# One mixture-of-experts attention sublayer of a decoder: five blocks of work put into one, with a new order of the expert matrices

### Which function is being tuned?

```python
def _gating(hidden_states, sim_matrix, gates):
    ...
    logits = _normalize(flat, -1) @ _normalize(sim_matrix, 0) - jax.nn.sigmoid(gates)
    gated = jax.nn.relu(logits)
    mask = _ste(gated)
    inactive = jnp.sum(mask, axis=1) == 0
    _, fb_idx = jax.lax.top_k(logits, MIN_EXPERTS)
    ...
    masked_logits = jnp.where(mask > 0, gated, -jnp.inf)
    return jax.nn.softmax(masked_logits, axis=-1).reshape(b, t, -1)
rw = _gating(hidden_states, sim_matrix, gates)
q = jnp.einsum('bte,bted->btd', rw, jnp.einsum('btc,ecd->bted', hidden_states, q_proj))
k = jnp.einsum('bte,bted->btd', rw, jnp.einsum('btc,ecd->bted', hidden_states, k_proj))
v = jnp.einsum('bte,bted->btd', rw, jnp.einsum('btc,ecd->bted', hidden_states, v_proj))
scores = jnp.einsum('bqd,bkd->bqk', q, k) * scale
scores = jnp.where(causal, scores, -jnp.inf)
attn = jnp.einsum('bqk,bkd->bqd', jax.nn.softmax(scores, axis=-1), v)
mixed = attn[:, :, None, :] * rw[..., None]
return jnp.einsum('bted,edc->btc', mixed, o_proj)
# the caller: x = x + L0_ffn(layernorm(x)), and the next sublayer takes layernorm(x)
```

### What was edited?

The q, k and v matrices come with the expert as the innermost index of their columns (64 times 16 in place of 16 times 64), so that the sum over experts reads neighbouring elements. The low parts of q's and k's matrices are subtracted on DVE; v's stays on POOL, which begins it after the first multiplication by the gate. The router's products use PSUM banks 6 and 7, the jobs of q and k take banks 0 to 5 and those of v banks 0 to 3; the warming matmuls of the router are gone. All is one block: jobs 0 to 2 need no gate, the scores stand between jobs 9 and 10, and the division by the sum of exp is folded into the gates (`gate_inverse`). Mixing, transposes, output products, the add to x and the layernorm go tile by tile. The tiles for exp and for the transposed mixture lie in the arena where the q, k and v matrices were.

```diff
-                for j in range(2):
-                    pool.wait_ge(high_done, j + 1)
-                    pool.wait_ge(root_done, 2 + j)
-                    pool.tensor_tensor(wl[:, j, :], W["qkv"[j]], wh[:, j, :].bitcast(F32), ALU.subtract).then_inc(root_done, 1)
+                pool.wait_ge(high_done, 3)
+                pool.wait_ge(weighed_done, 1)
+                pool.tensor_tensor(wl[:, 2, :], W["v"], wh[:, 2, :].bitcast(F32), ALU.subtract).then_inc(values_low, 1)
+                roots(norm, pool)
...
             @block.scalar
             def _(act):
+                for j in range(2):
+                    act.activation(wh[:, j, :], W["qkv"[j]], ACT.Copy).then_inc(high_done, 1)
                 act.activation(sig[:, :], W["gates"], ACT.Sigmoid).then_inc(sig_done, 1)
-                for j in range(3):
-                    act.activation(wh[:, j, :], W["qkv"[j]], ACT.Copy).then_inc(high_done, 1)
+                act.activation(wh[:, 2, :], W["v"], ACT.Copy).then_inc(high_done, 1)
...
+                def job(n):
+                    t, j = jobs[n]
+                    if n >= 3:
+                        last = n - 3 if n < values_from else n - 2
+                        pe.wait_ge(weighed_done, 2 * (last + 1))
+                    if t == 0 and j < 2:
+                        pe.wait_ge(low_done, j + 1)
+                    if t == 0 and j == 2:
+                        pe.wait_ge(values_low, 1)
+                    for h in range(2):
...
+                def score(t):
+                    if t == 0:
+                        pe.wait_ge(rows_copied, 2)
+                    pe.matmul(net.psum[:, 4 + t, 0:span[t]], qk[:, 0, t * P:(t + 1) * P], qk[:, 1, 0:span[t]], start=True, stop=True)\
+                      .then_inc(scores_done, 1)
...
+                def turn_mixed(t):
+                    pe.wait_ge(mixed_done, t + 1)
+                    if t == 0:
+                        pe.wait_ge(max_done, NT)
+                    if t >= 2:
+                        pe.wait_ge(added, t - 1)
...
-                net.keep_warm(pe, 2 * WARM_ROUTER)
+                for n in range(6):
+                    job(n)
+                turn_rows(0)
+                for n in range(6, 9):
+                    job(n)
+                turn_rows(1)
+                job(9)
+                for t in range(NT):
+                    score(t)
+                job(10)
+                job(11)
+                turn(0)
+                turn(1)
+                weigh(0)
+                turn(2)
+                weigh(1)
+                turn_mixed(0)
+                turn(3)
+                weigh(2)
+                turn_mixed(1)
+                project(0)
+                weigh(3)
+                turn_mixed(2)
+                project(1)
+                turn_mixed(3)
+                project(2)
+                project(3)
+                turn_rest(norm, pe, 0)
...
+                def split(j):
+                    dve.wait_ge(high_done, j + 1)
+                    dve.tensor_tensor(wl[:, j, :], W["qkv"[j]], wh[:, j, :].bitcast(F32), ALU.subtract).then_inc(low_done, 1)
+
+                def weigh(n):
+                    t, j = jobs[n]
+                    for h in range(2):
+                        dve.wait_ge(product_done, 2 * n + h + 1)
+                        dve.tensor_tensor(weighed[:, n % 2, h * half:(h + 1) * half, :],
+                                          net.psum[:, 2 * slot(n) + h, :].rearrange("p (d e) -> p d e", e=MIX),
+                                          gate[:, t, :].unsqueeze(1).broadcast_to([P, half, MIX]), ALU.mult).then_inc(weighed_done, 1)
+                    dve.wait_ge(weighed_done, 2 * n + 2)
+                    dve.tensor_reduce(qkv[:, t, j, :], weighed[:, n % 2, :, :], AX.X, ALU.add).then_inc(summed_done, 1)
...
-                dve.tensor_scalar(siminv[:, :], net.psum[:, 0, 0:MIX], 1e-24, None, ALU.max).then_inc(floor_done, 1)
+                dve.tensor_scalar(siminv[:, :], net.psum[:, 6, 0:MIX], 1e-24, None, ALU.max).then_inc(floor_done, 1)
+                split(0)
                 dve.wait_ge(root_done, 2)
...
                 ins.then_inc(sim_done, 1)
+                split(1)
                 dve.wait_ge(raw_done, 1)
...
-                    dve.tensor_reduce(qkv[:, t, j, :], weighed[:, n % 2, :, :].rearrange("p e d -> p d e"), AX.X, ALU.add)\
-                       .then_inc(summed_done, 1)
...
-        add_output(net, x, [[(mixed_c[:, c, t * P:(t + 1) * P], W["o"][:, c * D:(c + 1) * D]) for c in range(8)] for t in range(NT)], norm)
+                for job in range(10):
+                    weigh(job)
+                for t in range(NT):
+                    maximum(t)
+                weigh(10)
+                weigh(11)
+                copy(0)
+                for t in range(NT):
+                    if t + 1 < NT:
+                        copy(t + 1)
+                    invert(t)
+                    if t == NT - 1:
+                        add(0)
+                    mix(t)
+                for t in range(1, NT):
+                    add(t)
...
-                       **{j: by_chunk(i[f"L0_ffn_{j}_proj"].transpose(1, 0, 2).reshape(D, MIX * MIXD)) for j in "qkv"},
+                       **{j: by_chunk(i[f"L0_ffn_{j}_proj"].transpose(1, 2, 0).reshape(D, MIX * MIXD)) for j in "qkv"},
```

More of the change, by code:

```diff
@@ L1049, in L0_ffn @@
 def L0_ffn(net, W, x, xn, xc, parts, norm, start, **_):
+    jobs = [(t, j) for j in range(3) for t in range(NT)]
+    half = MIXD // 2
+    span = [(t + 1) * P for t in range(NT)]
+    values_from = 2 * NT
     with ExitStack() as ctx:
[L1052 to L1055, removed]
+        sb = lambda name, shape, dt=F32: net.sbuf(name, shape, dt, ctx=ctx)
+        gate, qkv = sb("gate", [P, NT, MIX]), sb("qkv", [P, NT, 3, MIXD])
         wh, wl = (sb(f"qkv_{part}", [P, 3, 2 * MIX * MIXD], F32R) for part in ("high", "low"))
@@ L1065, in L0_ffn @@
         fb, fb2 = sb("fb", [P, NT, MIX]), sb("fb2", [P, NT, MIX])
+        weighed, qk = sb("weighed", [P, 2, MIXD, MIX]), sb("qk", [MIXD, 2, T])
+        nmax, total, inverse = sb("nmax", [P, NT]), sb("total", [P, NT]), sb("inverse", [P, NT])
+        gate_inverse, probs_t = sb("gate_inverse", [P, NT, MIX]), sb("probs_t", [P, 2, T])
+        probs, scores = (W[j].rearrange("p (t n) -> p t n", t=NT) for j in "qk")
+        mixed = weighed[:, :, :, :].rearrange("p i d e -> p i (d e)").rearrange("p i (e d) -> p i e d", d=MIXD)
+        mixed_c = [W[j].rearrange("p (c n) -> p c n", n=T) for j in "kv"]
         with net.block() as (block, sem):
@@ L1070, in L0_ffn, with slot, output @@
             floor_done, root_done = sem("sums of squares kept above zero"), sem("1/norms")
-            high_done = sem("high part of a matrix")
+            high_done, low_done, values_low = sem("high part of a matrix"), sem("low part of q's or k's matrix"), sem("low part of v's matrix")
+            product_done, weighed_done, summed_done = sem("products"), sem("weighed"), sem("summed")
+            rows_turned, rows_copied = sem("q or k transposed"), sem("q or k copied")
+            scores_done, max_done, probs_done = sem("scores"), sem("maximum"), sem("exp of a tile")
+            turned_done, copied_done, out_done = sem("exp transposed"), sem("transpose copied"), sem("p @ v")
+            mixed_done, mix_turned, mix_copied = sem("mixed"), sem("half a mixed tile transposed"), sem("half a mixed tile copied")
+            product_out, added = sem("output of a tile"), sem("output of a tile added to x")
+            open_norm(norm, sem, (0, 1, 2, 3))
+            def slot(n):
+                return n % 3 if n < values_from else (n - values_from) % 2
+            def output(t):
+                return net.psum[:, 4 + 2 * (t % 2), 0:D]
             @block.sync
@@ L1092, in _ @@
                 act.wait_ge(exped, 1)
                 act.activation(e[:, :, :], e[:, :, :], ACT.Exp).then_inc(exped, 1)
+                for j in range(2):
+                    act.wait_ge(rows_turned, j + 1)
+                    act.activation(qk[:, j, :], net.psum[0:MIXD, 6 + j, :], ACT.Copy, scale=MIXD ** -0.5 if j == 0 else 1.0).then_inc(rows_copied, 1)
+                for t in range(NT):
+                    act.wait_ge(max_done, t + 1)
+                    act.activation(probs[:, t, 0:span[t]], scores[:, t, 0:span[t]], ACT.Exp, bias=nmax[:, t:t + 1], scale=-1.0,
+                                   accum_out=total[:, t:t + 1]).then_inc(probs_done, 1)
@@ L1095, in _ @@
+                act.wait_ge(probs_done, NT)
+                for t in range(NT):
+                    for h in range(2):
+                        act.wait_ge(mix_turned, 2 * t + h + 1)
+                        act.activation(mixed_c[h][:, :, t * P:(t + 1) * P],
+                                       net.psum[:, 4 + 2 * (t % 2) + h, :].rearrange("p (c n) -> p c n", c=4), ACT.Copy).then_inc(mix_copied, 1)
+                copy_turned(norm, act)
             @block.tensor
             def _(pe):
```

(90 more changed lines are left out.)

1 line of the change is left out of this document (added).

### What did one profiled run look like?

How to read it: one execution, slowest core, us unless ns; L and a number is a source line. 1 busy time by engine, 2 the same in 40 slices (tenths; PEclk the granted TensorE clock), 3 DMA queues, 4 the chain that set the end, 5 groups by cost and what they waited for, 6 DMA issues and landing times. The chain is left out here.

```text
span 3994.0 us, 49105 instructions
## 1 busy us (share of the span) xinstructions
PE 3280.2 (82%) x18465; PEld 2136.6 (53%) x18465; DVE 1972.2 (49%) x4645; ACT 1238.0 (31%) x2331; POOL 434.1 (11%) x413
## 2 busy tenths in 40 slices
PE   4789799778879977887997788798595888888898
PEld 2365555536555544655454555544594555455555
DVE  3664546466455555645555654554112535344343
ACT  1513236241323524222343332243131313222132
POOL 1010101110010112001010200111102001010100
PEclk9989899888989988898998889899797998988999
DMA  4000100200010020001001000101684010201101
GB/s 176 14 12 15 77 11 1 92 14 14 22 68 11 1 92 14 14 22 68 11 25 68 14 14 26 64 11 35 228 306 164 20 71 9 90 9 55 44 28 68
DMA packets 53216, 209.36 MB, mean 52 GB/s; under 512 B 4976, under 2 KB 37616, under 8 KB 41328
## 3 DMA queue, kind: packets, MB, share of 16 engines
q1 hardware_dynamic: 48128, 198.85, 13.3%
q0 software_dynamic: 1536, 4.20, 0.3%
q10 hardware_dynamic: 3312, 3.02, 0.2%
HBM read 186.89 MB, written 19.16 MB: 52 GB/s over the span
## 5 line engine op out<-in xcount | busy, mean ns | idle before, releaser
L799 DVE TENSOR_REDUCE nmax<-psum 128x1 f32<-128x512 f32 (+3 forms) x768 | 391.4, 551 | 160.3 <-PE psum L673 127.8
L324 POOL TENSOR_TENSOR rstd<-rstd,consts 128x1 f32<-128x1 f32 x160 | 94.6, 599 | 2095.1 <-DVE rstd L285 2095.1
L108 PE MATMUL psum<-select 128*128 128x512 f32 x616 | 220.7, 482 | 48.6 <-PEq L120 48.6
L891 ACT ACTIVATE probs_odd<-psum 128x1024 f32<-128x1024 f32 x192 | 155.7, 811 | 262.9 <-PE psum L701 186.2
L668 PE MATMUL psum<-ks,qs 64*128 64x512 f32 (+3 forms) x768 | 173.7, 446 | 62.3 <-DVE nmax L799 60.7
L346 ACT ACTIVATE xc<-psum 128x256 f32<-128x256 f32 x144 | 55.5, 385 | 487.0 <-PE psum L331 486.8
L1731 ACT ACTIVATE exps<-exps,nmax 128x512 f32<-128x512 f32 x256 | 183.3, 716 | 71.4 <-DVE nmax L1677 70.9
L1677 DVE CUSTOM_DVE_ANT_0 exps<-psum,mrows 128x512 f32<-128x512 f32 x256 | 166.1, 689 | 67.8 <-PE psum L1624 64.6
L891 ACT ACTIVATE probs_even<-psum 128x1024 f32<-128x1024 f32 x192 | 153.7, 811 | 111.3 <-PE psum L701 76.0
L668 PEld LDWEIGHTS psum<-ks,qs 64*128 64x128 f32 x768 | 75.0, 187 | 202.3 <-DVE nmax L799 121.0
L696 PE MATMUL psum<-qs,ks 64*128 64x512 f32 (+3 forms) x768 | 163.7, 418 | 6.8 <-ACT ks L857 5.9
(11 more groups left out here) (395 smaller groups left out, 6922.0 us busy)
## 6 DMA issues: line engine op xcount, KB each, us to landing
arena<-in_w SPq DMA_DIRECT2D x23, 1028.0 KB, 5.1
arena<-in_w SPq DMA_DIRECT2D x23, 1024.0 KB, 6.1
arena<-in_pack_L_ffn SPq DMA_DIRECT2D x4, 5184.5 KB, 15.1
arena<-in_pack_L_xattn SPq DMA_DIRECT2D x4, 4744.0 KB, 14.9
arena<-in_pack_L_ffn SPq DMA_DIRECT2D x4, 4120.0 KB, 12.7
arena<-in_pack_L_attn SPq DMA_DIRECT2D x5, 2432.0 KB, 9.0
arena<-in_pack_L_attn SPq DMA_DIRECT2D x9, 1280.0 KB, 5.6
arena<-ternary SPq DMA_DIRECT2D x4, 2056.0 KB, 7.9
```

What stands on the lines that cost most here:

```text
L108: pe.matmul(self.psum[:, bank, :], self.select[:, 0, :], self.select[:, 0:BANK // P, :], start=True, stop=True)
L799: dve.tensor_reduce(nmax[:, p, qt, n % 2:n % 2 + 1], net.psum[:, bank_of(s), 0:w], AX.X, ALU.max, negate=True).then_inc(row_read, 1)
L891: act.activation(probs(n)[:, :, lo:T], net.psum[:, first:first + 2, lo:T], ACT.Exp, scale=scale).then_inc(probs_done, 1)
```

### How long did it take before?

| | |
|---|---|
| median of 3 runs | 3995.84 us (3993.62 to 4009.27) |
| span of the profiled execution | 3994.0 us |
| its busy shares | PE 82%, PEld 53%, DVE 49%, ACT 31%, POOL 11% |

### What was expected?

DVE paced the jobs at 3.3 us; PE would become the limit at 2.7 us. The gain was 25.7 us a sequence, four times, about 100 us, less 2 us a sequence for waits: 3903 us, between 3872 and 3935.

### Did it help?

The kernel now needs 2.4% less time.

The changed kernel took 3907.15 us (median of 4 runs, 3904.32 to 3911.67) against 4002.56 us (4 runs) for the kernel before, timed beside it: ratio 0.976, 95% interval 0.974 to 0.978. The span of the profiled execution fell from 3994.0 to 3902.7 us.

What follows compares the result with a forecast made beforehand.

Steps and rivals of the forecast that it cites:

- The sum over experts: Jobs, on DVE: reading neighbours, a sum of 1024 elements should take about 1.15 us, against 1.96 us strided.
- PE would then set the pace of the jobs: Jobs: with DVE at 2.5 us a job, PE becomes the limit at 2.7 us.
- The gate was to be ready 4 to 5 us earlier: Router: simn falls from 4.64 to some 0.4 us; with a quicker start of what follows, gate ready near 208.7.
- The last sum was to end at 243: End of the jobs on DVE: last product at 241, last sum at 243, against 254.7 before, 12 us less.
- PE was to begin them near 202: Start of the jobs: PE begins near 202, partly at the lower clock.
- did not stand idle for the gate: Start of the jobs: PE, beginning them near 202, does not wait for the gate.
- the transposes of q and k, put at 2 us: Jobs stretch on PE: 2 us for these transposes, counted toward the last product at 241.
- the scores, put at 2.5 us: Jobs stretch on PE: 2.5 us for the scores, counted toward the last product at 241.
- The tail from the last sum to the last output product: PE has some 22 us left (output 14, mixture transposes 4, attention 4); last output product near 265.5 against 291.2.
- Scores and exp are done by then: Tail: scores and exp are already finished when the last sum ends, at 243.
- Mixing is hidden behind products: Tail: mixing runs behind PE's products, leaving PE some 22 us of work.
- The way to the other side: Without warming matmuls PE stays at 1.2 GHz; jobs (33 us) and output products (14 us) double: 21 us lost a sequence, 4080 us.

### Why was the prediction right in its total and where its steps missed?

The forecast was 3903 us, between 3872 and 3935, with a chance of 0.94 of faster; the kernel took 3907.15 us against 4002.56. The main cause of the gain is that PE, the engine with the most work, now does work where it stood still before or ran warming matmuls, because the six old blocks are one (the title counts five) and because the sums slow DVE less. In the first sequence (one run of the sublayer, from the router's first operation on DVE to the last add to x: 100.4 us before, 77.5 after) PE's idle time fell from 23.9 to 11.3 us, and 7.2 us of warming matmuls went. Of these 19.8 us, 10.0 lie before the gate is ready, where PE now does the first jobs (it began them 6.9 us ahead of the first multiplication by the gate), 6.7 in the jobs, where it had waited 8.2 us until DVE had ended its last sum, and 3.1 behind the last sum. The remaining 3.1 us are work at a higher granted clock: the scores took 2.42 us at 1.00 in place of 4.61 us at 0.50.

Run in steps, a sequence took 100.7 us before, 94.6 with the neighbouring sums alone, 80.2 with one block and DVE's low parts but the old order, and 77.6 with the new order. So of 23.1 us the sums gave 6.1, the single block with what comes with it (low parts on DVE, jobs before the gate, no warming matmuls) gave 14.3, and the new order 2.6. The 14.3 us lie in all three stretches: 2.9 up to the gate, 5.2 up to the last sum and 6.2 behind it. No run parts the block ends from what came with them, so what they cost by themselves is not shown.

- The sum over experts was put at 1.15 us by the contiguous sum of 2048 elements; it took 1.22. That PE would then set the pace of the jobs was right: in the kernel before with this part alone, the gate to the last sum took 35.5 us in place of 41.3, with PE busy 33.3. With strided sums put back, the changed kernel took 3948.7 us and a sequence 9.1 us more.
- The gate was to be ready 4 to 5 us earlier; it was 2.9 us earlier (19.2 us from the block's start, against 22.1). The step that failed was to take only the gain of the two small `simn` products on DVE (4.64 us, now 0.39) and to leave POOL's power, on which they wait, as it was: beside DVE's subtraction of q's low part it took 4.88 us in place of 2.91, and that took back 1.97 of the 4.25. (DVE's `logit`, which no longer overlaps a subtraction on POOL, gave 0.61: 0.23 us in place of 0.84.) With both subtractions put back on POOL it took 2.91 again, but then both simn operations waited, 8.91 us, and the kernel took 3935.7 us.
- The last sum was to end at 243, and ended at 243.75 in a block that had begun 0.7 us earlier, so 1.5 us late. The delay arose before the jobs: PE was to begin them near 202, 10.7 us behind the block's start, and began 12.3 us behind it, since its products of simn waited for POOL's slower power. From there PE had no wait up to its last product, and did not stand idle for the gate, as forecast. The terms of this stretch held roughly: the transposes of q and k, put at 2 us, took 1.2, and the scores, put at 2.5 us, took 2.4.
- The tail from the last sum to the last output product was to take 22.5 us, and took 23.9 in place of 36.5. PE's work was sized about rightly (22 us; it was busy 22.7). The 2 us taken off for waits were needed: PE waited 1.91 us for the first copy, and its next group of eight transposes took 1.97 us in place of about 1.06.
- "Scores and exp are done by then" came true and brought nothing. With the scores put behind all products of v the changed kernel took 3903.6 us, no slower, and a sequence 75.6 us in place of 77.6, since PE could do them while DVE finished the last job. The changed kernel is not the best one.
- "Mixing is hidden behind products" was right but small: in the changed kernel with all transposes of the mixture ahead of all output products, a sequence took 3.4 us more and the kernel 3919.5 us. Most of the tail's gain did not need the order by tile.
- The way to the other side, a clock that stays low without the warming matmuls, did not come. The matmuls of the first job came 0.43 us apart, at the lower level of 1.2 GHz (granted clock 0.50 from 202.8 to 208.0), but while the gate was still being worked out; from 208.4 us on they came 0.23 us apart, and from the gate to the last sum the granted clock was 1.00, that is 2.4 GHz, against 0.94 before. With strided sums put back, where PE waits for DVE, it was 0.96.

The sum itself is a little off: four times 25.7 us are 102.8, not 100, and less 8 us for waits its terms give 3901 us. That the total came out so near is in part luck: the late start of the jobs (1.5 us) and the longer tail (1.4 us) together came near the 2 us a sequence that had been taken off for waits between tiles alone, and a sequence gained 23.1 us where 23.7 were forecast.

So the total was right for a reason that the prediction gave only in part: it credited the new places of the scores and of the mixing with what one block gives already in the old order. There the stretch from the gate to the last add took 61.0 us in place of 72.4 with the neighbouring sums alone, and the new order took 2.6 us more off.

### What carries over to other kernels?

Where the engine with the most work stands idle at the ends of blocks, put the blocks into one before polishing the order inside: here the first gave 14.3 us a sequence (with DVE's low parts, the first jobs ahead of the gate and no warming matmuls) and the second 2.6. Try each part of a new order by itself: the tail tile by tile gave 3.4 us, and the early scores took 2.1 back. Lay out matrices so that the index that is summed is innermost, and expect of it only what the next limit leaves: 0.74 us a sum was saved, 12 sums are 8.9 us, and the kernel before gave 5.8 of them. When work goes from one engine to another, price its new neighbours too: a subtraction of 2.28 us, moved to DVE, made POOL's power 1.97 us longer.

### What did the runs show of the hardware?

DVE and POOL held each other up, and which waited depended on who started first. A DVE product of 128x16 from two SBUF tiles took 0.17 us when it started 0.1 us ahead of POOL's subtraction, and 4.4 us when it came behind one; with both subtractions put back on POOL in the changed kernel, two of them took 8.91 us beside POOL's 8.95. POOL's power of 128x16 took 2.91 us alone and 4.88 us beside DVE's subtraction of 2.28 us. The Trainium skill, "SBUF — State Buffer", section "Who interferes with whom", states that a DVE instruction with two SBUF inputs contends with GpSimd instructions that read SBUF, and that the order of issue decides which of them blocks; these times agree. Two of DVE's multiplications of a PSUM bank by the gate took 1.28 us beside POOL's subtraction of v's low part, as they did behind it. That agrees with the same section's sentence that a DVE instruction with at most one SBUF input, outside the 2-port modes, does not contend with GpSimd.

A sum of 1024 elements that lie 64 apart (256 bytes) took 1.96 us, of neighbours 1.22 us. The Trainium skill, "SBUF — State Buffer", section "Specifications (TRN2)", gives lines of 16 bytes and a penalty for each access to a new one; the direction agrees, with a factor of 1.6 for this sum. Only this one stride was run.

A lower clock of PE stood behind its waits. In the kernel before, the scores came behind waits of 8.18 and 0.93 us and took 4.61 us at a granted clock of 0.50; between two jobs without a wait they took 2.42 us at 1.00. In the changed kernel, behind waits of 1.91 and 0.77 us, eight transposes took 1.97 us at 0.50; with the scores behind all products of v, where PE had waited 0.42 and 0.78 us, eight took 1.09 us at 1.00. That the waits alone lower the clock was not tried, and the shapes of the matmuls ahead differ too: in one block with the old order, a wait of 0.72 us stood ahead of the scores, which took 2.42 us at 1.00, and the next 5.8 us had a granted clock of 0.51.
